# A Macaron block with a long convolution: Toeplitz matrix cleared by ScalarE alone, u of two tiles added by TensorE, products of ones between TensorE's stages, a new order

## The diff under test

ScalarE clears all of `t_mat` in eight pieces, and the transfer that filled one half is gone; the placing of the taps waits for the eight pieces. The impulse response is summed, turned and split earlier in VectorE's order. For the first two tiles TensorE multiplies u (with the epsilon column beside it) by the identity into the bank into which the projection then accumulates; squares, scaling and the residual of these tiles read that bank, and VectorE no longer sums or squares them. TensorE gets products of ones at seven places. The last ScalarE instruction is now an Exp on one column, the first one no longer is. Besides, the order is changed on every engine; the diff is cut to its core, and left out are the further moves in the order, the new semaphores and a memset of the epsilon column of u.

```diff
-ZERO_PIECES = 4
+ZERO_PIECES = 8
...
-        u_sb, y_sb, sq = sb("u_sb", [P, TILES, D]), sb("y_sb", [P, TILES, D + 1]), sb("sq", [P, TILES, D + 1])
+        u_sb, y_sb, sq = sb("u_sb", [P, TILES, D + 1]), sb("y_sb", [P, TILES, D + 1]), sb("sq", [P, TILES, D + 1])
...
-            return {1: ps_v, 3: ps_x1}.get(p, ps_proj)
+            return {1: ps_v, 2: bank[0][:, 0, :], 3: ps_x1}.get(p, ps_proj)
...
-            def fill_taps():
-                sp.wait_ge(t_zeroed, ZERO_PIECES)
-                sp.dma_start(t_mat[:, C // 2:C, :], t_mat[:, 0:C // 2, :]).then_inc(t_filled, 16)
...
             def place_taps(q):
                 if q == 0:
-                    sp.wait_ge(t_filled, 16)
+                    sp.wait_ge(t_zeroed, ZERO_PIECES)
                     sp.wait_ge(impulse_stored, 16)
...
+            def add_u(t):
+                if t == 0:
+                    pe.wait_ge(ident_ready, 1)
+                    pe.wait_ge(eps_ready, 1)
+                    pe.wait_ge(x2_stored, NB)
+                else:
+                    pe.wait_ge(v_copied, NB)
+                pe.wait_ge(u_ready, t + 1)
+                pe.matmul(proj_slot(t)[:, 0:D + 1], ident[:], u_sb[:, t, :], start=True, stop=False,
+                          skip_group_check=True)
+
             def project_out(p):
                 pe.wait_ge(gated, p + 1)
                 if p == 0:
                     pe.wait_ge(mlp_w_ready, 1)
-                elif p % 2 == 0:
-                    pe.wait_ge(y_sum, p - 1)
+                elif p == T4:
+                    pe.wait_ge(scanned, 1)
+                elif p == PIECES - 1:
+                    pe.wait_ge(z_normed, 1)
+                    pe.wait_ge(xy_first, 1)
...
-                    last = pe.matmul(proj_slot(p)[:, t * P:(t + 1) * P], yx[:, at], wo, start=True, stop=True)
+                    last = pe.matmul(proj_slot(p)[:, t * P:(t + 1) * P], yx[:, at], wo, start=p >= T4, stop=True,
+                                     skip_group_check=True)
...
             keep_warm(ps_x2, 10)
             spread_poles()
+            keep_warm(ps_x2, 5)
             ffn_transpose(0)
+            keep_warm(ps_x2, 3)
             total(0)
+            keep_warm(ps_x2, 7)
             total(1)
             ffn_up(0, 0)
             ffn_transpose(1)
             ffn_up(0, 1)
+            keep_warm(ps_x2, 7)
             down_first(0, 0)
...
             carried(1)
+            add_u(0)
+            add_u(1)
+            keep_warm(ps_x1, 3)
             project_out(0)
+            keep_warm(ps_x1, 1)
             project_out(1)
             project_out(2)
+            keep_warm(ps_x1, 11)
             z_transpose(0)
...
             act.wait_ge(consts, 1)
-            warm_table(0, ACT.Exp)
             clear_taps(0)
             clear_taps(1)
             clear_taps(2)
             clear_taps(3)
+            clear_taps(4)
             decays()
             q_powers()
-            v_powers()
+            clear_taps(5)
+            clear_taps(6)
             weight_sum(0)
             ffn_split_hi(0)
+            v_powers()
+            clear_taps(7)
             weight_sum(1)
             warm_table(1, ACT.Gelu)
...
             square(0)
+            square(1)
             square(2)
             square(3)
             z_split_hi(0)
             z_split_hi(1)
+            gate_gelu(0, 0)
+            z_split_hi(2)
             square(4)
...
+            ffn_split_hi(4)
+            warm_table(3, ACT.Gelu)
             ffn_gelu(4, 0)
...
             ffn_gelu(7, 3)
+            warm_table(0, ACT.Exp)
...
-                    last = dve.tensor_scalar(zm[:, i % 2, t, :], y_sb[:, tile, 0:D], r_z[:, tile:tile + 1], None,
+                    last = dve.tensor_scalar(zm[:, i % 2, t, :], proj_slot(t)[:, 0:D] if i == 0 else y_sb[:, tile, 0:D],
+                                             r_z[:, tile:tile + 1], None,
...
+            def add_first(t):
+                dve.wait_ge(squared, t + 1)
+                dve.wait_ge(u_ready, t + 1)
+                dve.tensor_tensor(xres[:, t, :], proj_slot(t)[:, 0:D], xres[:, t, :], ALU.add).then_inc(xy_first, 1)
...
+            sum_states()
             ffn_residual(0)
+            impulse_rows()
+            impulse_skip()
+            impulse_high()
             row_stats(MIX, 0)
             aggregate(MIX, 0)
-            sum_states()
-            impulse_rows()
             ffn_split_lo(3)
-            impulse_skip()
+            impulse_low()
             ffn_residual(1)
-            impulse_high()
...
             gate_y(0)
+            turn_y(2)
             gate_y(1)
-            turn_y(2)
-            sum_y(0)
-            sum_y(1)
             gate_y(2)
-            square(1)
             turn_y(3)
+            add_first(0)
             turn_y(4)
             sum_y(2)
             z_norm(0)
             gate_y(3)
             gate_y(4)
+            add_first(1)
```

More of the change, by code:

```diff
@@ L578, in gate_up @@
                     pe.wait_ge(glu_done, j - 2)
+                elif j == 0:
+                    pe.wait_ge(xy_first, T4)
                 elif j == 1:
-                    pe.wait_ge(y_sum, 4)
+                    pe.wait_ge(y_sum, 2)
                 for part, m in enumerate((f, NG + f)):
@@ L592, in gate_down @@
                 else:
-                    pe.wait_ge(y_sum, PIECES)
+                    pe.wait_ge(y_sum, PIECES - T4)
                 for t in range(T4):
@@ L616, in _ @@
             ffn_up(2, 0)
+            ffn_transpose(3)
             ffn_up(2, 1)
-            ffn_transpose(3)
             down_first(1, 0)
@@ L630, in _ @@
             mix_transpose(0)
+            down_first(3, 0)
             down_last(3, 0)
@@ L633, in _ @@
             down_last(3, 1)
+            v_hi(0)
             mix_transpose(1)
-            v_hi(0)
             v_lo(0)
@@ L676, in _ @@
             gate_up(1, 1)
+            gate_up(1, 2)
             z_transpose(3)
             gate_down(0)
-            gate_up(1, 2)
+            gate_up(2, 0)
             z_transpose(4)
-            gate_up(2, 0)
             gate_up(2, 1)
             gate_down(1)
-            ffn_transpose(4)
             gate_up(2, 2)
@@ L688, in _ @@
             gate_up(3, 2)
+            ffn_transpose(4)
             gate_down(2)
+            ffn_up(4, 0)
             ffn_transpose(5)
-            ffn_up(4, 0)
             ffn_up(4, 1)
             gate_down(3)
-            ffn_transpose(6)
             ffn_up(5, 0)
             ffn_up(5, 1)
+            ffn_transpose(6)
             down2_wide(4, 0)
             down2_split(4, 0, 0)
-            ffn_up(6, 0)
-            ffn_up(6, 1)
             down2_split(4, 0, 1)
@@ L704, in _ @@
             down2_split(4, 1, 0)
+            ffn_up(6, 0)
+            ffn_up(6, 1)
             down2_split(4, 1, 1)
+            down2_wide(5, 0)
+            down2_split(4, 1, 2)
             ffn_transpose(7)
-            down2_split(4, 1, 2)
-            down2_wide(5, 0)
             down2_split(5, 0, 0)
@@ L830, in square @@
                 act.wait_ge(eps_ready, 1)
-                act.wait_ge(y_sum, t + 1 if t < T4 else t // T4 + T4)
-                act.activation(sq[:, t, :], y_sb[:, t, :], ACT.Square, scale=D ** -0.5,
+                if t < T4:
+                    act.wait_ge(proj_mm, t + 1)
+                else:
+                    act.wait_ge(y_sum, t // T4)
+                act.activation(sq[:, t, :], proj_slot(t)[:, 0:D + 1] if t < T4 else y_sb[:, t, :], ACT.Square, scale=D ** -0.5,
                                accum_out=z_ss[:, t:t + 1]).then_inc(squared, 1)
@@ L864, in _ @@
             ffn_gelu(0, 0)
+            ffn_gelu(0, 1)
             ffn_split_hi(1)
-            ffn_gelu(0, 1)
             ffn_gelu(0, 2)
-            warm_table(3, ACT.Gelu)
             ffn_gelu(0, 3)
             ffn_gelu(1, 0)
+            ffn_split_hi(2)
             ffn_gelu(1, 1)
-            ffn_split_hi(2)
             ffn_gelu(1, 2)
@@ L875, in _ @@
             ffn_gelu(2, 0)
+            ffn_split_hi(3)
             ffn_gelu(2, 1)
             ffn_gelu(2, 2)
-            ffn_split_hi(3)
             ffn_gelu(2, 3)
@@ L883, in _ @@
             ffn_gelu(3, 3)
+            mix_split_hi(0)
             warm_table(2, ACT.Gelu_apprx_tanh)
-            mix_split_hi(0)
             mix_split_hi(1)
@@ L894, in _ @@
             input_norm(1)
+            input_norm(2)
             copy_v(2)
             mix_split_hi(3)
-            input_norm(2)
+            split_xvT(1)
             input_norm(3)
-            split_xvT(1)
             input_norm(4)
+            input_norm(5)
             copy_v(3)
+            input_norm(6)
+            store_x2(0)
+            input_norm(7)
             split_xvT(2)
-            store_x2(0)
-            input_norm(5)
-            input_norm(6)
             store_x2(1)
@@ L909, in _ @@
             store_x2(2)
-            input_norm(7)
             store_x2(3)
@@ L919, in _ @@
             z_split_hi(1)
+            gate_gelu(0, 0)
```

(104 more changed lines are left out.)

33 lines of the change are left out of this document (11 added, 22 removed).

## What the kernel has to compute

```python
x = x + 0.5 * ffn(layernorm(x))          # ternary W1, W2; exact gelu
u = layernorm(x)
z = rmsnorm(u, pre_norm_w) @ in_proj_w.T # 3 * 128 channels
z = causal_conv3(z) + short_b; x2, x1, v = split(z)
h = sum_s residues * exp(log_poles * t)  # impulse response, 16 poles a channel
xv = x1 * v
y = (causal_conv(xv, h) + xv * D_skip) * x2
y = y @ out_proj_w.T + u
zm = rmsnorm(y, post_norm_w)
x = x + y + gelu(zm @ l1_w.T) * (zm @ l2_w.T) @ l3_w.T
x = x + 0.5 * ffn(layernorm(x))
```

## Baseline

| what | value |
|---|---|
| time, median of 2 runs | 83.15 us (82.91 to 83.38) |
| the profiled execution: its time, span of its slowest core | 82.67 us, 80.9 us |
| spans of the 8 cores | 78.3 to 80.9 us |
| busy TensorE, VectorE, ScalarE, GpSimd | 85%, 75%, 59%, 55% |
| products on TensorE | 741 |
| granted clock of TensorE 32 to 40 us, 40 to 42, 42 to 44, 44 to 46 | 1.00, 0.63, 0.52, 1.00 |
| 46 to 48 us, 48 to 54, 54 to 56, 56 to the end | 0.83, 0.50, 0.96, 1.00 |
| ScalarE's first weight sum, second weight sum, first gelu start at | 6.33, 8.82, 11.37 us |

### Its profile

The page is one execution under the profiler, slowest core; times in us unless marked ns, Lnnn a source line. Parts: engine busy times, 40 slices in busy tenths (PEclk is TensorE's granted clock), DMA queues, the critical chain, the costliest instruction groups (busy, mean ns, idle before and its releaser), DMA issues. The chain is left out here.

```text
span 80.9 us, 2073 instructions; the slowest of 8 cores (78.3 to 80.9 us)
## 1 busy us (share of the span) xinstructions
PE 68.6 (85%) x741; PEld 59.6 (74%) x741; DVE 60.8 (75%) x193; ACT 47.7 (59%) x124; POOL 44.5 (55%) x67
## 2 busy tenths in 40 slices
PE   3974297997999999999497548999999998997980
PEld 2603254795999988888497338999899997795970
DVE  5948859459988987675991797637989977999670
ACT  3996677367288198999900015357262649949700
POOL 6795497895789778991000033337530305995910
PEclk9999999999999999999956975569999999999999
DMA  0899980003136982065500000000000000001212
GB/s 24 181 83 261 395 296 21 0 1 50 30 58 223 309 91 32 18 97 85 85 8 0 0 8 4 0 0 0 0 0 4 0 8 0 0 0 48 83 58 80
DMA packets 12822, 5.34 MB, mean 66 GB/s; under 512 B 11014, under 2 KB 11912, under 8 KB 12684
## 3 DMA queue, kind: packets, MB, share of 16 engines
q1 hardware_dynamic: 12804, 5.20, 26.5%
q10 hardware_dynamic: 8, 0.01, 0.0%
HBM read 3.07 MB, written 0.56 MB: 45 GB/s over the span
## 5 line engine op out<-in xcount | busy, mean ns | idle before, releaser
L1370 POOL TENSOR_TENSOR rstd<-mv,mhalf 128x2 f32<-128x2 f32 x12 | 8.7, 722 | 12.9 <-DVE mv L986 12.9
L425 PE MATMUL bank<-w_wide,h 128*128 128x128 f32 x84 | 13.3, 294 | 0.0
L780 ACT ACTIVATE h<-banks,small_in 128x256 f32<-128x256 f32 x23 | 9.7, 475 | 4.7 <-PE banks L404 4.6
L425 PEld LDWEIGHTS bank<-w_wide,h 128*128 128x128 f32 x84 | 11.4, 200 | 0.2
L1381 POOL TENSOR_TENSOR r_z<-z_ss,mhalf 128x2 f32<-128x2 f32 x4 | 2.9, 721 | 15.6 <-DVE sq L1167 10.6
L992 DVE TENSOR_SCALAR xn<-xres,mv,rstd 128x128 f32<-128x128 f32 x16 | 7.3, 497 | 1.8 <-POOL rstd L1370 1.8
L832 ACT ACTIVATE sq<-y_sb 128x129 f32<-128x129 f32 x7 | 2.1, 306 | 8.9 <-DVE y_sb L1161 8.9
L403 PE MATMUL banks<-xnT_hi,w 128*128 128x256 f16 x24 | 7.1, 321 | 0.1
L583 PE MATMUL bank<-zT_hi,l_hi 128*112 128x256 f16 x24 | 7.2, 298 | 0.0
L584 PE MATMUL bank<-zT_lo,l_hi 128*112 128x256 f16 x24 | 7.1, 297 | 0.0
L585 PE MATMUL bank<-zT_hi,l_lo 128*112 128x256 f16 x24 | 7.1, 296 | 0.0
(11 more groups left out here) (164 smaller groups left out, 212.2 us busy)
## 6 DMA issues: line engine op xcount, KB each, us to landing
t_mat<-t_mat SPq DMA_DIRECT2D x1, 1024.0 KB, 5.5
mlpw<-mlp_w SPq DMA_DIRECT2D x1, 592.0 KB, 8.6
mixw<-mix_w SPq DMA_DIRECT2D x1, 576.0 KB, 7.4
t_mat<-impulse_dram SPq DMA_DIRECT2D x4, 128.0 KB, 4.6
out<-xres SPq DMA_DIRECT2D x3, 128.0 KB, 2.2
xres<-x SPq DMA_DIRECT2D x2, 128.0 KB, 4.6
w_raw<-w1t SPq DMA_DIRECT2D x1, 256.0 KB, 3.0
w_raw<-w2t SPq DMA_DIRECT2D x1, 256.0 KB, 6.2
```

What stands on the lines that cost most here:

```text
L425: mm = pe.matmul(o, h32[:, n % 2, f, cut], w2_wide[:, f, :], start=False, stop=last and f == fs[-1])
L780: act.activation(h32[:, n % 2, f, :], ps, ACT.Gelu, bias=bias, scale=2.0).then_inc(gelu_done, 1)
L1370: pool.tensor_tensor(rstd[:, which, span(i)], mv[:, which, span(i), 1], mhalf[:, span(i)], ALU.pow)\
```

## Timing with the edit

Faster: a run takes 5.4% less time than it did.

The kernel with the change took 78.34 us (median of 11 runs, 77.5 to 78.9) against 82.81 us (median of 10 runs, 81.94 to 83.38) of the kernel before on the same chip: ratio 0.946, 95% interval 0.941 to 0.951. The profiled execution took 78.34 us, with a span of 76.6 us on its slowest core (74.8 to 76.6 us over the eight); the mean granted clock is 0.999 to 1.000 on every core, where it was 0.936 to 0.957 before. Not every execution is that clean: over twelve recorded executions of the changed kernel a core's mean clock was 0.976 to 0.978 in 5 of 96 cases. In the kernel before it was 0.979 or less on every core of every execution recorded.

What follows compares the result with a forecast made beforehand. From 48 us on a chain behind the convolution with TensorE full, set by the late Toeplitz start and the low clock. 1.1 + 1.4 + 0.5 - 0.4 = 2.6 us, from 83.15 to 80.5 us, range 78.6 to 82.5.

Steps and rivals of the forecast that it cites:

- The start of the first stage: Kernel's start: ScalarE's four more clearing pieces cost 2.4 us, products of ones quicken the first products; 0.4 us counted lost.
- The clock from 48 to 54 us: Behind the convolution: products of ones in TensorE's gaps hold the clock, granted at 0.50 before; 1.4 us saved.
- The Toeplitz products 1.1 us earlier: Before the Toeplitz products: without fill transfer and with earlier impulse, the placed matrix lands well before; 1.1 us saved.
- The sum on VectorE off the way: Ahead of the first squares: VectorE's sum (two of them, 0.52 us) leaves the way; 0.5 us saved.
- The other side: From first z transpose: clock still falls, eleven products of ones delay it 1.2 us; start's clearing costs 2 us; 84.8 us.

## Looking back

### Why the prediction missed

It forecast 80.5 us (range 78.6 to 82.5); the time was 78.34 us. The direction was right, and the gain was 4.5 us instead of 2.6, each against the time that it was counted from. The cause is TensorE's clock in more of the kernel than the forecast looked at.

**The main cause.** TensorE runs at its full pace in two places where it ran at half of it, and the 37 products of ones that fill its gaps make most of the difference. With everything of the change but these products the kernel took 81.89 us against 82.55 us before (ratio 0.990); with them the ratio is 0.946. So in the changed kernel 4.4 per cent of the time hang on them, give or take 0.8. With only the 22 in the first feed-forward stage left out the ratio is 0.982, so they bring 3.6 per cent, give or take 0.9: the last pair of products at half pace starts at 16.1 to 16.8 us without them and at 12.8 us at the latest with them, and the first tap product, with which the mixer begins, comes at 25.86 us instead of 27.42. With only the 15 behind the convolution left out the ratio is 0.958, so they bring 1.2 per cent, give or take 1.1: without them the clock fell in 12 of 32 cases (eight cores in each of four executions), with them in 5 of 96. In the kernel before it fell on every core, in the profiled execution somewhere between 39 and 54 us.

**It needs a second thing.** The same 37 products put into the kernel before brought nothing (82.96 us against 82.55). TensorE then waited up to 3.3 us in one piece for the placed taps of the Toeplitz matrix, and its clock fell to 0.50 behind that wait. Moving one GpSimd instruction, the low half of `q_pairs`, ahead of the bias rows removed the wait on all eight cores of the profiled execution and gave 0.972 of before (0.954 to 0.990). The rest of the change, of which this move is a part, also holds the clock without any product of ones on many cores: in ten executions of the changed kernel without them it stayed up in 48 of 80 cases, and in none before. That gain hardly shows in the ratio of 0.990, because the same kernel starts slower: its first tap product comes at 27.67 us, before at 26.45.

**Point by point.**

- *The start of the first stage: forecast 0.4 us lost, by ScalarE's four more clearing pieces less what the products of ones give back.* This step failed most: the stage came out 0.6 us earlier (first tap product at 25.86 us instead of 26.45). Both terms were wrong. The clearing does not reach the end of the stage: with four pieces and the fill transfer again, the first feed-forward product started 0.4 us sooner and the first tap product still came at 25.87 us, as TensorE waits for the bias rows of GpSimd in between. What costs is the GpSimd instruction that was moved ahead of the bias rows: TensorE waits for these rows 1.0 us instead of 0.55, and in the kernel before with all products of ones the move alone brought the first tap product from 25.22 to 26.46 us. And the 22 early products of ones give back 1.56 us, which the forecast had put below the cost. What I overlooked is in the trace of before: products of 256 columns start 0.21 us apart up to 16 us and 0.11 us apart from 18 us, though the clock row reads 1.00 throughout. The Trainium skill, page "TensorE: Matmul & The Clock Gate", section "Wait — 56ns, not 53.3ns?", gives the columns divided by 1.2 GHz as the cold pace and divided by 2.4 GHz plus 2.5 ns as the warm one; for 256 columns that is, as an estimate from the page, 213 and 109 ns, and both paces of this trace agree with it.
- *The clock from 48 to 54 us: forecast 1.4 us saved.* The mechanism was right, and the size was near. On 16 cores that kept the old order, had the products of ones and held the clock, the way from the last product of the convolution to the last one of the MLP took 21.05 us, against a mean of 22.74 us before: 1.7 us are the clock. The forecast left out the low stretch at 40 to 44 us altogether: from the first Toeplitz product to the end of the convolution 4.30 us became 3.80. How much of that is the clock is open, as 4.16 us stood there at a clock of 1.00 when the early products alone were left out. And it gave the products of ones behind the convolution the whole credit: without those 15 the clock still held on five of eight cores of the profiled execution, and only 1.2 per cent of the time was lost.
- *The Toeplitz products 1.1 us earlier: the size was right by luck, the cause was not the one that decides.* They start 1.26 us closer to the state products that run ahead of them. I named the fill transfer and the late impulse. With the fill transfer put back the kernel stayed at 0.951 of before, with the impulse late at 0.950, with both at 0.947, and no wait came back. The two do move the taps, whose last transfer lands at 33.6 us with the change and at 35.5 us with both undone; but before it landed at 39.5 us, and TensorE asks for it at 38 us. The larger part is the head of SyncE's queue: it works in order, its first transfers wait for the low half of `q_pairs`, and the new order of GpSimd starts that 3.5 us sooner (at 11.9 instead of 15.4 us on core 0), so that what stands behind moves up. Whether the fill transfer or the impulse alone would have been enough in the kernel before was not run.
- *The sum on VectorE off the way: forecast 0.5 us.* It was sized too large. From the convolution's end to the first product of the gated MLP the cores with the clock at 1.00 take 5.25 us with the change, and 5.44 us where VectorE still adds u: 0.2 us at most, with the other moves in the order in it. Another 0.45 us (15.16 instead of 15.61) come from the new order in the gated MLP, which the forecast did not have.
- *The other side: slower by a falling clock, 84.8 us.* It did not happen with the change. The kernel before with all the products of ones and a late queue shows it: clock 0.50 from 39.2 to 52.8 us on one core, and a span of 81.5 us there against 76.4 us on the fastest. The median was then 82.96 us, no gain, and not a loss of 2 us.

### What to carry to other kernels

A gap of TensorE has two prices, the wait itself and the low clock behind it. Here products that nobody reads, put into the gaps, bought back the second price, most of all in the first stage, where the real products ran at half pace for longest; with a wait of 3.3 us left in the kernel they bought nothing. Other places and numbers of such products were not tried. Read the pace from the distance of equal products, not from the clock row alone, and take the price of a low clock from cores of the same kernel that did not have it. When a transfer is late, look at what the first entry of its queue waits for before blaming the transfers ahead of it for their size, and count what the instruction that you move up holds back: here TensorE's wait for the bias rows.

### What the runs showed of the hardware that was not expected

- The profile's clock row read 1.00 from the first instruction on while products of 256 columns started 0.21 us apart: up to 16 us in the kernel before and up to 17 us without the early products of ones. Only one core of all these profiles has a low entry before 38 us (0.50 from 15.4 to 18.8 us, in the changed kernel with the fill transfer put back).
- The Toeplitz products, 32 columns each, hardly care for the clock: 96 of them took from 40.1 to 42.7 us at a granted clock of 0.63 and 0.52 and from 39.0 to 41.4 us at 1.00, 26 and 25 ns apiece. The Trainium skill, page "TensorE: Matmul & The Clock Gate", section "Wait — 56ns, not 53.3ns?", has a floor of about 25 ns between starts however few the columns; the second figure agrees.
- A wait for a transfer is not a constant from one execution to the next: with the same code ahead of it, the first Toeplitz product stood 3.24 us behind the first state product in one execution and 2.40 us in another, possibly on another chip (means of eight cores). The last of the four transfers landed at 39.5 us in the first and at 37.6 us in the second.
